# Splitting unread products around a landing, moving a scan, and giving query norms their own signal

### What does this kernel compute?

```python
x = L0_attn_x
x = x + 0.5 * _L0_ffn_ref(_layernorm(x), W_base, b_base, W_router, A_w, B_w)
x = x + _L0_attn_ref(_layernorm(x), Wq, bq, Bq, Aq, Wk, bk, Bk, Ak, Wv, bv, Bv, Av, Wo, bo, Bo, Ao)
x = x + 0.5 * _L0_ffn_ref(_layernorm(x), W_base, b_base, W_router, A_w, B_w)
x = x + 0.5 * _L1_ffn_ref(_layernorm(x), gate_weight, up_weight, down_weight, topk_idx, topk_weight)
x = x + _L1_attn_ref(_layernorm(x), wq_down, q_norm_w, wq_up, wq_rope, wkv_down, kv_norm_w, wkv_up, wk_rope, wo)
x = x + 0.5 * _L1_ffn_ref(_layernorm(x), gate_weight, up_weight, down_weight, topk_idx, topk_weight)

# the mixture (_L1_ffn_ref): rows sorted by expert, three products, a weighted sum per token
perm = jnp.argsort(flat_expert)
xs = x[tok_sorted]
g = jax.lax.ragged_dot(xs, jnp.swapaxes(gate_weight, 1, 2), group_sizes)
u = jax.lax.ragged_dot(xs, jnp.swapaxes(up_weight, 1, 2), group_sizes)
o = jax.lax.ragged_dot(_silu(g) * u, jnp.swapaxes(down_weight, 1, 2), group_sizes) * flat_weight[perm][:, None]

# the latent attention normalises queries and keys (rms_norm) before its up-projections
qc = rms_norm(x @ wq_down, q_norm_w)
kvc = rms_norm(x @ wkv_down, kv_norm_w)
```

### What does the change do?

- `first_layer`, TensorE: 14 unread products in place of 10 before the transposes `("h", 1, 1)`, three before the product `("l", 1, 1, 0)`, and 18 at five steps of batch 0 (`IDLE_AT`), each ahead of the side work of that step.
- `first_layer`, VectorE: `scan` moves from step 29 of `i = -1` to step 15, and `bases` with the halving of the weights moves from step 0 of `i = 0` to step 18 of `i = -1`.
- `first_layer`, GpSimd: the routing also waits for the first four maxima.
- `moe_stage`, TensorE: the unread products (36 in the first, 44 in the second stage) become 8 (22), then a wait for the landing of all scattered rows, then 5 (7).
- `latent_stage`: VectorE's `norms` makes all query norms first and signals `qn_ready`, then the key norms and `kv_ready`; the query transposes wait for `qn_ready`. TensorE has 30 unread products in place of 24 before the first query transposes, and seven between the first two queries.

```diff
--- before.py
+++ after.py
@@ -362,7 +362,8 @@
                 if n >= 2:
                     pe.wait_ge(w_free[n % 2], n // 2)
 
-            IDLE = {("q", 0, 0): 10, ("h", 1, 1): 10}
+            IDLE = {("q", 0, 0): 10, ("h", 1, 1): 14}
+            IDLE_AT = {2: 3, 8: 4, 11: 4, 12: 3, 13: 4}
             IDLE_LAST = {("ao", B - 1, 0): 3, ("ao", B - 1, 1): 3, ("x", 2, B - 1, 0): 7, ("h", 2, B - 1): 2}
             INVERT_AT = {("x", 2, B - 1, 0): (0, 1), ("h", 2, B - 1): (2,)}
 
@@ -421,6 +422,8 @@
                                             start=(k == 0), stop=(k == KD - 1))
                     elif kind == "l":
                         _, n, b, c = key
+                        if (n, b, c) == (1, 1, 0):
+                            stay_warm(pe, psO, ident, 3)
                         emptied(pe, ("h", n, b))
                         for j in range(2):
                             ins = pe.matmul(out[:, j * D:(j + 1) * D], hidT[:, (2 * c + j) * P:(2 * c + j + 1) * P],
@@ -522,6 +525,8 @@
                             stay_warm(pe, psO, ident, 1)
                     if live(g - 2):
                         score(g - 2, kt, n)
+                if i == 0:
+                    stay_warm(pe, psO, ident, IDLE_AT.get(p, 0))
                 if p % 2 == 0 and live((4 * (g - 2) + kt - 1) // 4):
                     values(4 * (g - 2) + kt - 1)
                 side(i, p)
@@ -809,15 +814,15 @@
                 if i == -1 and p == QT:
                     absorb(0, 4)
                     first_rows(1)
+                if i == -1 and p == QK:
+                    scan()
                 if i == -1 and QK < p <= QK + 4:
                     terms(p - QK - 1)
+                if i == -1 and p == QK + 3:
+                    dve.tensor_scalar(weight[:, :], weight[:, :], 0.5, None, ALU.mult)
+                    bases()
                 if i == -1 and p == QK + 2:
                     absorb(4, 8)
-                if i == -1 and p == F1 + TH:
-                    scan()
-                if i == 0 and p == 0:
-                    dve.tensor_scalar(weight[:, :], weight[:, :], 0.5, None, ALU.mult)
-                    bases()
                 if i == B and p == 0:
                     halves()
                 if i == B and p in ONES_AT:
@@ -936,6 +941,7 @@
                     pool.wait_ge(drained, CHUNKS)
                     pool.wait_ge(scanned, 1)
                     pool.wait_ge(based, 1)
+                    pool.wait_ge(u_free, 4)
                     step(pool.tensor_tensor(cums, cums, run, ALU.add))
                     step(pool.tensor_tensor(ec(cums), ec(cums), off.unsqueeze(2).to_broadcast([P, NE, NC]), ALU.add))
                 elif part == 1:
@@ -1241,7 +1247,10 @@
         def _(pe):
             pe.wait_ge(weights_in[0], weights_in[1])
             pe.wait_ge(stored, 1)
-            stay_warm(pe, psY[1], ident, 36 if latent is not None else 44)
+            stay_warm(pe, psY[1], ident, 8 if latent is not None else 22)
+            for h in range(2):
+                pe.wait_ge(placed[h], 16 * TPB * TOPK * B // 2)
+            stay_warm(pe, psY[1], ident, 5 if latent is not None else 7)
             expert = {}
             for b in range(-1, NRUN + 2):
                 m = b + 1
@@ -1414,9 +1423,9 @@
         psP = ctx.enter_context(nc.psum_tensor("a1_psP", [P, 1536], F32))
         psU = ctx.enter_context(nc.psum_tensor("a1_psU", [P, 512], F32))
         psO = ctx.enter_context(nc.psum_tensor("a1_psO", [P, 512], F32))
-        (dstep, pstep, u_ready, u_free, xn_ready, ss_ready, kv_ready, kn_ready, q_part, q_ready, a_done, nb_ready,
+        (dstep, pstep, u_ready, u_free, xn_ready, ss_ready, qn_ready, kv_ready, kn_ready, q_part, q_ready, a_done, nb_ready,
          exp_done, quotient, turned, pT_ready, v_done, o_copied, out_done, ptick, xd_ready) = (sem(n) for n in (
-             "dstep", "pstep", "u_ready", "u_free", "xn_ready", "ss_ready", "kv_ready", "kn_ready", "q_part", "q_ready",
+             "dstep", "pstep", "u_ready", "u_free", "xn_ready", "ss_ready", "qn_ready", "kv_ready", "kn_ready", "q_part", "q_ready",
              "a_done", "nb_ready", "exp_done", "quotient", "turned", "pT_ready", "v_done", "o_copied", "out_done",
              "ptick", "xd_ready"))
         outs, OPENS = [psU[:, 0:D], psU[:, D:2 * D], psA[:, 0:D], psA[:, 512:512 + D]], (0, 2, 3)
@@ -1445,7 +1454,7 @@
                             ins = pe.matmul(psU[:, e * ND:(e + 1) * ND], xT[:, k * L + j * P:k * L + (j + 1) * P],
                                             la.down[:, k * ND:(k + 1) * ND], start=(k == 0), stop=(k == KD - 1))
                 elif kind == "qT":
-                    pe.wait_ge(kv_ready, b + 1)
+                    pe.wait_ge(qn_ready, b + 1)
                     for j in range(TPB):
                         ins = pe.transpose(psU[0:QR, j * P:(j + 1) * P], qn[:, j * QR:(j + 1) * QR], ident[:, :])
                 elif kind == "k":
@@ -1518,12 +1527,14 @@
                     pe.wait_ge(added, 2 * TOPK)
                     stay_warm(pe, psO, ident, 32)
                 elif key == ("qT", 0, 0):
-                    stay_warm(pe, psO, ident, 24)
+                    stay_warm(pe, psO, ident, 30)
                 elif key[0] != "k":
                     stay_warm(pe, psO, ident, 3)
                 side(key)
             for h in range(2):
                 queries(h)
+                if h == 0:
+                    stay_warm(pe, psO, ident, 7)
             for S in range(STEPS):
                 if S < HEADS:
                     scores(S, 0)
@@ -1701,8 +1712,10 @@
                 link(dve.tensor_scalar(two(sv, 1), two(ss, 1), 1.0 / KVR, 1e-6, ALU.mult, ALU.add))
                 inverse_root(dve, link, sv[:, :], sr[:, :], st[:, :])
                 for j in range(TPB):
-                    dve.scalar_tensor_tensor(out=qn[:, j * QR:(j + 1) * QR], in0=dn[:, j * ND:j * ND + QR],
-                                             scalar=sr[:, 2 * j:2 * j + 1], in1=la.norm[:, 0:QR], op0=ALU.mult, op1=ALU.mult)
+                    ins = dve.scalar_tensor_tensor(out=qn[:, j * QR:(j + 1) * QR], in0=dn[:, j * ND:j * ND + QR],
+                                                   scalar=sr[:, 2 * j:2 * j + 1], in1=la.norm[:, 0:QR], op0=ALU.mult, op1=ALU.mult)
+                ins.then_inc(qn_ready, 1)
+                for j in range(TPB):
                     ins = dve.scalar_tensor_tensor(out=kn[b % 2][:, j * 192:j * 192 + KVR], in0=dn[:, j * ND + QR:j * ND + QR + KVR],
                                                    scalar=sr[:, 2 * j + 1:2 * j + 2], in1=la.norm[:, QR:QR + KVR],
                                                    op0=ALU.mult, op1=ALU.mult)
```

### What did one profiled run look like?

The page is one execution under the profiler, slowest core; times in us unless marked ns, Lnnn a source line. Parts: engine busy times, 40 slices in busy tenths (PEclk is TensorE's granted clock), DMA queues, the critical chain, the costliest instruction groups (busy, mean ns, idle before and its releaser), DMA issues.

```text
span 1472.9 us, 22405 instructions
## 1 busy us (share of the span) xinstructions
PE 1279.2 (87%) x6657; PEld 831.1 (56%) x6658; DVE 949.2 (64%) x2794; ACT 668.8 (45%) x1700; POOL 490.9 (33%) x493
## 2 busy tenths in 40 slices
PE   6879888898887499998879889889889998799997
PEld 4554243343325488886545455556555655678886
DVE  7686758777778322234598978886888694133334
ACT  2205655556672055553245444554455353255550
POOL 3054040062224545552211211251143142455550
PEclk9879999999999699999999999999999999899999
DMA  8627543065303356544010000020000102355647
GB/s 285 112 25 121 181 78 52 1 138 164 144 29 154 104 204 203 190 156 172 15 43 30 29 1 1 12 104 1 1 33 26 58 28 88 113 194 187 206 142 300
DMA packets 79120, 151.89 MB, mean 103 GB/s; under 512 B 11677, under 2 KB 60254, under 8 KB 75422
## 3 DMA queue, kind: packets, MB, share of 16 engines
q1 hardware_dynamic: 63310, 108.59, 25.7%
q0 software_dynamic: 15264, 41.70, 7.9%
q10 hardware_dynamic: 432, 0.17, 0.0%
HBM read 85.29 MB, written 64.75 MB: 102 GB/s over the span
## 4 chain that ended last, share of the span: by engine, by line
PE 56%; DVE 28%; ACT 6%; issue 6%; DMA 3%; SPq 0%; POOL 0%; DVEq 0%; ACTq 0%; POOLq 0%
PE m_psG L1267 12%; PE m_psY L1283 5%; DVE a_t L1720 5%; DVE a_mx L919 4%; DVE a_nb L1728 3%; PE a_psA L1481 3%; PE a_psO L479 3%; PE m_psX L1258 3%; PE a_psU L1460 3%; PE a_psU L454 3%; ACT a_pr L1589 3%; PE a_psO L1504 2%; DVE a_q L1716 2%; PE a_psU L1469 2%; PE a_psW L420 2%
## 5 line engine op out<-in xcount | busy, mean ns | idle before, releaser
L167 POOL DMA_INDIRECT outs_dram<-m_ys,dest x190 | 182.2, 959 | 162.5 <-ACT m_ys L1188 139.3
L1589 ACT ACTIVATE a_pr<-a_psA,a_nb 128x512 f32<-128x512 f32 (+3 forms) x256 | 132.6, 525 | 218.8 <-DVE a_nb L1728 217.9
L1208 DVE TENSOR_TENSOR m_hm<-m_psG,m_sg 128x128 f32<-128x128 f32 x190 | 55.4, 292 | 250.6 <-ACT m_sg L1182 150.3
L919 DVE TENSOR_REDUCE a_mx<-a_psU 128x1 f32<-128x512 f32 x256 | 164.0, 684 | 67.6 <-PE a_psU L454 62.8
L1267 PE MATMUL m_psG<-arena,m_xgT 128*128 x760 | 200.1, 386 | 3.7 <-ACT m_xgT L1176 2.4
L1646 POOL TENSOR_TENSOR a_q<-a_q,a_t 64x512 f32<-64x512 f32 x64 | 80.8, 1263 | 353.9 <-DVEq L1723 333.6
L167 POOL DMA_INDIRECT rows_dram<-a_xd,slot x112 | 114.2, 1020 | 159.3 <-DVE a_xd L147 74.5
L605 ACT ACTIVATE a_P<-a_psS 128x512 f32<-128x512 f32 x256 | 142.7, 597 | 52.3 <-PE a_psS L465 45.4
L1267 PEld LDWEIGHTS m_psG<-arena,m_xgT 128*128 128x128 f32 x760 | 129.3, 190 | 20.5 <-issue 9.1
L1728 DVE TENSOR_REDUCE a_nb<-a_psA 128x1 f32<-128x512 f32 (+3 forms) x256 | 113.4, 485 | 35.6 <-PE a_psA L1483 26.4
L454 PE MATMUL a_psU<-arena 96*128 96x512 bf16 x256 | 105.3, 411 | 27.9 <-DVE a_mx L919 26.0
(11 more groups left out here) (299 smaller groups left out, 2327.1 us busy)
## 6 DMA issues: line engine op xcount, KB each, us to landing
m_xg<-rows_dram SPq DMA_DIRECT2D x46, 512.0 KB
arena<-in_mo_w SPq DMA_DIRECT2D x9, 2048.0 KB
arena<-part_dram SPq DMA_DIRECT2D x96, 128.0 KB
arena<-outs_dram SPq DMA_DIRECT2D x20, 512.0 KB, 4.1
rows_dram<-a_P SPq DMA_DIRECT2D x6, 1024.0 KB, 14.3
part_dram<-a_part SPq DMA_DIRECT2D x16, 384.0 KB, 5.6
rows_dram<-arena SPq DMA_DIRECT2D x6, 1024.0 KB, 14.8
arena<-outs_dram SPq DMA_DIRECT2D x6, 1024.0 KB, 13.2
```

Source lines behind the costliest of these rows:

```text
L167: pool.indirect_dma_start(out=rows_dram, out_offset=bass.IndirectOffsetOnAxis(ap=slot[:, c:c + 1], axis=0), in_=row, in_offset=None).then_ ...
L919: dve.tensor_reduce(mx[g % 2][:, 4 * kt + qt:4 * kt + qt + 1], psU[n % 2][:, :], AX, ALU.max).then_inc(u_free, 1)
L1589: ins = act.activation(pr[S % 2][:, AT[t]:AT[t] + (t + 1) * P], psA[:, AT[t]:AT[t] + (t + 1) * P], ACT.Exp, bias=nb[S % 2][:, t:t + 1], sc ...
```

### How long did it take before?

| what | us |
|---|---|
| median of 3 runs | 1464.69 |
| lowest and highest | 1462.06, 1466.74 |
| the profiled execution | 1474.78 |
| its span in the trace | 1472.9 |
| TensorE busy | 1279.2 (87%) |
| VectorE busy | 949.2 (64%) |
| ScalarE busy | 668.8 (45%) |
| GpSimd busy | 490.9 (33%) |
| share of the chain that ended last | TensorE 56%, VectorE 28%, ScalarE 6%, issue 6%, DMA 3% |

### What happened to the run time?

Change in run time: -0.39%.

| | before | after |
|---|---|---|
| median, us | 1464.46 (9 runs) | 1459.22 (9 runs) |
| lowest to highest | 1462.06 to 1469.97 | 1454.98 to 1466.49 |
| ratio after / before | | 0.9961, 95% interval 0.9944 to 0.9978 |
| profiled execution, us | 1474.78 | 1460.13 |

The kernel became faster by 5.2 us by the medians (1464.46 - 1459.22, or 0.36%), and by 0.39% by the ratio. The interval of the ratio does not hold 1. The forecast was 1457.7 us with a range of 1451 to 1464.5.

A forecast was written before the change was run, and what follows sets the result against it. It took TensorE's unread products to delay the first expert stage's opening and VectorE to be nearly full ahead of the first maxima. Terms 4 + 1.5 + 1 + 0.5 = 7 us gave 1457.7 us, range 1451 to 1464.5.

The forecast's parts named there:

- 4 of the 7 us, for the first expert stage's opening: First expert stage's opening: with five products after the scatters' landing, the first transpose starts about 5.5 us earlier, 4 us net.
- The second expert stage: 0.5 us forecast: Second expert stage's opening: unread products end when the rows are barely there, so fewer products save 0.5 us.
- a colder start might eat the saving: Second expert stage: a colder start of TensorE may eat the 0.5 us saved by fewer unread products.
- Layer 0: 1.5 us forecast: Layer 0, ahead of the first maxima: moved scan and base offsets plus added products take 1.5 us off the path.
- the one about TensorE's clock: Layer 0, 70 to 100 us: added products should raise the granted clock of 0.78; part of the 1.5 us.
- the one about VectorE's slack: Layer 0: scan and base offsets leave a stretch with VectorE busy 27.87 of 30 us for one with slack; part of 1.5 us.
- The latent stage: 1 us forecast: Latent stage's opening: earlier query norms' signal and added products standing in waits save 1 us.
- only the second: Latent stage: added products stand in waits, so the clock of 0.80 between 722 and 735 us should rise; part of 1 us.
- The earlier signal: Latent stage: the query norms' signal comes four operations sooner; part of the 1 us.
- the largest term: First expert stage's opening: first transpose about 5.5 us earlier, 4 us net of the 7 us sum.

### Why the time came out in the range, and one term did not

**The main cause.** The gain comes from the changes in layer 0 and in the latent stage, and not from the expert stages; in layer 0 it goes with a higher granted clock of TensorE. With everything but the expert stages changed, the kernel took 0.9968 (0.9948 to 0.9989) of the time before, against 0.9961 (0.9944 to 0.9978) for the whole change; with the expert stages alone changed it took 1.0007 (0.9986 to 1.0028). Layer 0 alone gave 0.9982 (0.9963 to 1.0000) and the latent stage alone 0.9990 (0.9970 to 1.0010). Their product, 0.9972, is that of the two together within the intervals. Each of the last two has 1 at the edge of its interval or inside; that they share the gain rests on the sum and on the traces. The traces place 0.9 to 2.9 us in layer 0 and 1.3 us in the latent stage's opening; where the rest of the 5.2 us lies is not shown. One kernel doesn't fit well: with both parts changed, and with 31 and 37 unread products ahead of the wait for the scatters in the expert stages in place of 8 and 22, it took 0.9985 (0.9966 to 1.0003), and why is open.

The clock is more than one trace's affair. Its mean over the whole execution had a median of 0.951 to 0.952 in 54 timed runs of the kernel before, of 0.950 and 0.953 with the expert stages or the latent stage alone changed (10 and 12 runs), and of 0.957 with layer 0 alone changed (12 runs). Some 60 of 1460 us at 0.91 to 0.94 in place of 0.81 make a rise of that size (0.004 to 0.005).

**The step that failed: 4 of the 7 us, for the first expert stage's opening.** The prediction took from the profile that the unread products there outlast the landing of the expert rows by some 5.5 us, and that a shorter run of them behind the landing would give back 4 us. In the profiled execution before, they did: TensorE did 24 records in 3.59 us, then came records one to three at a time with gaps for which the profile names no releaser, then 36 more in 7.12 us, up to 516.68 us:

```profile
497.08 3.59 PE L162 MATMUL m_psY<-ident 128*128 128x128 f32 x24
501.02 0.49 PE L162 MATMUL m_psY<-ident 128*128 128x128 f32 x2 [0.34 <-issue]
...
503.16 0.50 PE L162 MATMUL m_psY<-ident 128*128 128x128 f32 x3 [1.05 <-issue]
...
508.13 1.09 PE L162 MATMUL m_psY<-ident 128*128 128x128 f32 x3 [1.74 <-issue]
```

But this was one execution of 1474.78 us against a median of 1464.46. In a kernel with the same code up to that stage, the same 36 products took 9.12 us without a gap and ended 5.83 us before the first rows landed, and in one with all 36 kept behind the other changes they took 9.02 us and ended 4.57 us before. In all seven other traces, with the old run of products there or a changed one, the first transpose follows the last exponential of layer 0 by 59.3 to 60.5 us, against 65.8 us in the profiled execution before. The count of products sets nothing there: the landing does. SyncE began to fetch the rows 57.2 to 58.3 us after the last exponential in all eight traces, the one before included (57.9 us). The prediction had the two numbers that could have warned it: the span of 1472.9 us beside a slowest timed run of 1466.74 us at that time, and, in the trace itself, 19.6 us for work that at the rate of its first records (3.59 us for 24) takes 10.8 us.

**The second expert stage: 0.5 us forecast, about nothing measured.** Split around the landing, the seven last products lie on the path: the first transpose starts 28.9 to 29.0 us after the last output product in the three kernels with the split, and 27.9 to 28.0 us in the four other variants, whether 29 or 44 products run ahead (30.3 us in the profiled execution before, where they too came with gaps). What the delay buys is a faster first block: without a product behind the landing the first gate and up products took 2.07 us, with them 1.61 us, and 1.03 us is the figure of a later block. Counted from the issue of the loads, the fourth block's gate products started after 9.4 us with the seven products behind the landing and after 8.8 us without. The forecast foresaw that a colder start might eat the saving; on these rows the delay is larger than what the warmer start gives back, and the times of the two kernels (0.9961 and 0.9963 of before) don't tell them apart.

**Layer 0: 1.5 us forecast, 2.6 us measured alone (interval 0 to 5.4 us, 0.9963 to 1.0000 of 1465.87).** The direction held; of the two reasons given, the one about TensorE's clock held, and the one about VectorE's slack did not. The prediction said that the scan would go to where VectorE has slack. It takes 4.41 us in its new place, as it did in the old one (4.42), and in four of the five traces with it the first maximum starts 30.3 us after the first query-key eviction in place of 27.6 to 27.9 us (in the fifth, of the kernel with layer 0 alone changed, 27.5 us). VectorE's timeline of the kernel after shows how it begins:

```profile
43.06 4.41 DVE L761 TENSOR_TENSOR_SCAN arena<-arena 128x2048 f32<-128x2048 f32 x1
...
47.39 0.40 DVE L153 CAST a_part<-a_qf 128x512 bf16<-128x512 f32 x1
...
74.65 1.28 DVE L924 TENSOR_REDUCE a_mx<-a_psU 128x1 f32<-128x512 f32 x2
```

The first term to be split off a query was ready when ScalarE ended its eviction (it started at 44.36 us and took 0.69 us), and waited for the scan until 47.39. So the slack in the new place was smaller than the scan. The lateness goes on to the weights that VectorE adds up next, and TensorE, which waits for them, stands still. Its value products of the kernel before and of the kernel after, one fence each:

```profile
51.60 1.97 PE L444 MATMUL a_psW<-aw,a_xT 128*128 128x256 f32 x8 [1.32 <-DVE aw L685]
```

```profile
53.43 3.52 PE L447 MATMUL a_psW<-aw,a_xT 128*128 128x256 f32 x8 [3.55 <-DVE aw L690]
```

In the four traces with the late first maximum TensorE stood still for 3.5 to 3.7 us there, its granted clock fell to the lower level for 3.4 us, and the eight products took 3.4 to 3.7 us. In the fifth, where the scan held VectorE up for 1.1 us and not for 2.2 to 2.4 us, TensorE stood still for 2.35 us, the clock did not fall, and they took 1.97 us, as before. At ScalarE's fourth eviction of the query-key products the kernel after is 3.8 us late, 2.2 us by the scan and 1.6 us by the clock, and 2.4 us are left at the first maximum.

What pays is the stretch behind: from the first to the 65th maximum 82.0 to 82.1 us in place of 83.9 to 85.5 us, with a granted clock of 0.91 to 0.94 of full speed between 70 and 130 us in place of 0.80 to 0.81. Of the two levels, 1.2 and 2.4 GHz, TensorE held the lower one for 22.5 to 23.9 us of these 60 us without the change and for 6.8 to 10.2 us with it. The Trainium skill, "TensorE: Matmul & The Clock Gate", Part 1, "What's actually happening", says that TensorE's clock is halved when it has been idle and is full once it has been kept busy; the value products above, slow behind a pause of 3.5 us and not behind one of 1.3 us, agree with it. Net of the later start, the way from the first eviction to the 65th maximum got 1 us shorter in these four traces (from 113.4 to between 112.3 and 112.5 us) and 2.0 us shorter where the pause was the smaller one (from 111.5 to 109.5 us); up to the last exponential it is 0.9 to 1.6 us and 2.9 us. So 1.5 us was of the right size, with a loss in it that the prediction had not counted. How much of the shorter stretch is owed to the added unread products, how much to VectorE's lighter load and how much to GpSimd's added wait was not tested: no kernel had one without the others.

**The latent stage: 1 us forecast, 1.3 us in the trace, 1.5 us measured alone (interval -1.5 to 4.4 us).** The five traces with the earlier signal for the query norms and the added unread products all take 30.5 us from the first norm to the fifth query, those without 31.8, 31.9 and 33.7 us. The size was right within what can be measured. Of the two reasons given, the rows show only the second. The earlier signal let the query transposes start 0.8 us sooner (5.1 in place of 5.9 us after the first norm), but the first query product started 7.2 us after it in seven of the eight traces, with the change and without. The 1.3 us appear at the third query: in two of the traces without the change the granted clock fell to the lower level for 6.8 us between the second and the fourth query product, in the third (layer 0 alone changed) for 13.7 us from just before the first, and in the five with it the clock did not fall there. So the 1.3 us go with the clock, which the added products can have kept up; no kernel had the signal without the products. The traces before and after also differ by 5.1 us in the heads that follow (472.9 and 467.8 us), which looks like a large part of the result and isn't shown to be one: with the latent stage changed alone, the heads again took 472.9 us. Over the eight traces their time goes with the time that TensorE spent at the lower clock in them: 20 to 22 us at 466.8 to 467.8 us (the kernel after and two variants), 27 us at 469.8, and 31 to 34 us at 472.5 to 472.9 us. In all eight the clock fell at much the same places, 30 to 34, 82 to 86, 181 to 188, 294 to 318 and 437 to 444 us after the fifth query; only in the five longer ones did it fall at 125 to 127 us as well. The three short ones have both layer 0 and the latent stage changed, but so has a fourth, with 472.5 us; what decides whether the clock falls there was not found.

**Why the sum still came out.** Forecast were 4 + 1.5 + 1 + 0.5 = 7 us. Measured were about 0 for the two expert stages, and 2.6 and 1.5 us for the other two parts alone, 4.1 us together, against 5.2 us for the whole. That the forecast of 1457.7 us came within 1.5 us of the measured 1459.22 us is luck: 4.5 of its 7 us were not there, and the others came out larger. The range held because its slower part covered the case that the largest term was wrong. Had the term been left out, the forecast would have been 1462.2 us (1464.69 - 2.5).

**What stays open.** Why TensorE's unread products came with gaps in the profiled execution before is not known. My theory that instructions come slowly while the scatters run fell in its plain form: in the kernel with 31 products before the wait, and in the one with all 36, the scatters ran as well, and the products ran without a gap. VectorE stood still in the same microseconds: it made the inverted slots at 505.67 us, though TensorE's products for them end at 497.28 us in the trace; in the kernel with the latent part alone the same step came at 493.40 us, 0.4 us after those products. So something held both engines in that execution. Gaps of the same kind, up to 1.6 us, stand among the 44 products of its second expert stage.

### What carries over to other kernels?

Before a term of a forecast is read off one trace, compare the profiled execution with the timed runs, and the time of a group of equal instructions with the rate of its first ones; here one execution with 5.4 us of its own looked like a fault of the code. Work that nobody reads is free ahead of a wait that ends later, and on the path as soon as it stands behind it, so keep it on the near side unless the warm start is measured to be worth the delay. Moving an operation off a busy stretch helps only by what the new place has to spare; ask which operation the moved one now stands in front of, and which engine will stand still for it, for its clock can fall in that pause.

### What did the runs show of the hardware?

Equal instructions can take twice as long in one execution as in another on the same kind of chip: 36 unread products took 19.6 us in one execution and 9.12 us in another. The heads of the latent stage took 467.8 us in one trace and 472.5 us in another of a kernel with the same code in that stage. The granted clock fell five to eight times over the heads, at much the same places in all eight traces, and the five longer stretches have one or more falls besides. Eight products behind a pause of 3.55 us took 3.52 us at a clock that had just fallen, and 1.97 us behind a pause of 1.32 us. The Trainium skill, in the same Part 1 of "TensorE: Matmul & The Clock Gate", calls the number of matmuls at the lower clock variable from run to run; these traces are of different kernels, so they agree with it only in that the code of the stage doesn't explain the difference.
